# Gathers that add their rows to the loaded edge attributes, and edge attributes in four buffers

**Profiler page.** One profiled execution on the slowest core, in us unless ns is written; L12 is line 12 of the kernel. 1 busy time (PEld: TensorE's weight loads), 2 busy tenths in 40 slices (PEclk: granted clock), 3 DMA queues, 4 the chain that ended last, 5 costly groups with the idle time before them and its releaser, 6 DMA issues. The chain is left out here.

```text
span 2638.8 us, 36231 instructions
## 1 busy us (share of the span) xinstructions
PE 1882.1 (71%) x10110; PEld 1479.9 (56%) x10111; DVE 1234.1 (47%) x3939; ACT 802.6 (30%) x1670; POOL 1175.9 (45%) x1123
## 2 busy tenths in 40 slices
PE   3456666666666777777675989762429999999993
PEld 3344444444444454445444878652418888888883
DVE  7434454445454554545453444553315454445441
ACT  3111222222121222212221345632214444444441
POOL 1665666667666665665562000225751222222221
PEclk7766877778777888777787999555759999999997
DMA  6545555456455555545552700557932322232224
GB/s 218 199 155 176 178 174 189 165 173 203 156 182 177 194 182 177 177 162 177 167 179 95 235 0 0 174 164 188 264 90 41 48 47 45 44 48 44 44 48 114
DMA packets 186340, 362.47 MB, mean 137 GB/s; under 512 B 41376, under 2 KB 135581, under 8 KB 172807
## 3 DMA queue, kind: packets, MB, share of 16 engines
q1 hardware_dynamic: 99308, 199.22, 22.5%
q0 software_dynamic: 74144, 155.59, 22.5%
q10 hardware_dynamic: 12795, 6.60, 1.2%
HBM read 292.91 MB, written 74.69 MB: 139 GB/s over the span
## 5 line engine op out<-in xcount | busy, mean ns | idle before, releaser
L187 POOL DMA_INDIRECT gathered<-xn_rows,src_table x832 | 840.2, 1010 | 499.1 <-issue 257.3
L793 PE MATMUL bank<-edge_attr,dst_select 128*128 128x256 f32 x1664 | 569.1, 511 | 396.7 <-ACT edge_attr L721 233.1
L793 PEld LDWEIGHTS bank<-edge_attr,dst_select 128*128 128x128 f32 x1664 | 429.7, 265 | 532.1 <-ACT edge_attr L721 256.6
L1807 PE MATMUL bank<-rowsT_parts,expert_weights 128*128 128x256 f16 x3564 | 409.5, 274 | 10.2 <-issue 6.4
L1807 PEld LDWEIGHTS bank<-rowsT_parts,expert_weights 128*128 x3564 | 346.5, 98 | 59.4 <-issue 18.0
L1774 POOL DMA_INDIRECT output_rows<-expert_out,token_index x108 | 167.5, 1551 | 475.4 <-DVE token_index L1927 446.9
L623 DVE TENSOR_TENSOR edge_attr<-gathered,edge_attr 128x256 f32<-128x256 f32 x832 | 346.2, 417 | 0.7 <-issue 0.7
L612 DVE TENSOR_SCALAR dst_select<-iota_window,dst_partition 128x128 f32<-128x128 f32 x832 | 255.0, 307 | 133.5 <-DMA gathered<-xn_rows,src_table 87.8
L721 ACT ACTIVATE edge_attr<-edge_attr 128x2048 f32<-128x2048 f32 x104 | 198.2, 1906 | 343.1 <-DVE edge_attr L623 235.4
L633 DVE SCALAR_TENSOR_TENSOR node_sum<-bank,in_first_tile,node_sum 128x256 f32 x104 | 50.2, 482 | 534.1 <-remote 241.8
L1820 PE MATMUL bank<-expert_weights,gated_parts 128*128 x1836 | 209.3, 273 | 0.6 <-DVE gated_parts L1922 0.6
(11 more groups left out here) (274 smaller groups left out, 2058.8 us busy)
## 6 DMA issues: line engine op xcount, KB each, us to landing
edge_attr<-in_edge_attr SPq DMA_DIRECT2D x104, 1024.0 KB
dispatched_rows<-empty_row SPq DMA_DIRECT2D x2, 7410.0 KB, 36.1
rows<-dispatched_rows SPq DMA_DIRECT2D x55, 260.0 KB
gathered<-xn_rows,src_table POOLq DMA_INDIRECT x832
raw_weights<-in_L_ffn_w SPq DMA_DIRECT2D x16, 640.0 KB
out<-output_rows SPq DMA_DIRECT2D x1, 6250.0 KB, 22.0
rows_in<-xn_rows SPq DMA_DIRECT2D x48, 128.0 KB
rows_in<-in_x SPq DMA_DIRECT2D x48, 128.0 KB
```

The source lines that it names most:

```text
L187: pool.indirect_dma_start(out=k.GA[h][:, e, :], out_offset=None, in_=k.xn_d[:, :], in_offset=bass.IndirectOffsetOnAxis(ap=k.src[:, b, e:e ...
L793: last = pe.matmul(WINP[b % 2][:, 0:C], SEL[b % 3][:, e, :], EA[b % 3][:, e, :], start=e == 0, stop=e == EK - 1)
L1807: last = pe.matmul(bank[:, jj * TT:(jj + 1) * TT], w(e, wp, at + b * step, 128), X16[h][:, xp, b, :], start=n == 0, stop=n == 3 * CB - 1)
```

**Old kernel.**

| | before |
|---|---|
| median of 3 runs | 2,630.61 us (2,604.41 to 2,642.68) |
| the profiled execution | 2,640.58 us, span 2,638.8 us |
| busy in the span | TensorE 71%, VectorE 47%, GpSimd 45%, ScalarE 30% |
| gathers, first to last start | 71.1 to 1,404.9 us |
| TensorE clock over the span, share of full speed | 0.811 |

**Computes.**

```python
xn = _layernorm(x, axis=-1)
...
src, dst = (edge_index[0], edge_index[1])
msg = jax.nn.relu(x[src] + edge_attr)          # x is xn here; edges are sorted by dst
agg = jnp.zeros_like(x).at[dst].add(msg)
h = x + agg
```

**Patch.** The gathers write into the edge attribute buffers with an addition on the way, each after its block's load has landed. The gather buffers and the adds on VectorE are gone. There are four edge attribute buffers instead of three; the first two blocks are loaded already in the layer norm stage. ScalarE's relu waits for the gathers, VectorE builds the 0/1 matrices of the next block without waiting for gathers, and TensorE waits for the matrices, and for the evacuation of its PSUM bank, itself. Two more waits on TensorE (in the key and query passes) replace orderings that had followed from the adds.

```diff
@@ tables
-    k.GA = [k.sb(f"gathered{h}", [128, EK, C], F32, st) for h in range(2)]
-    k.g_in = [k.sem(f"gathered_in{h}") for h in range(2)]
+    k.EA = [k.sb(f"edge_attr{h}", [128, EK, C], F32, st) for h in range(2)]
+    k.g_in = [k.sem(f"gathered_in{h}") for h in range(NEA)]
+    k.ea_in = [k.sem(f"edge_attr_in{h}") for h in range(NEA)]
...
-def gather(k, pool, b, h):
-
+def load_edges(k, sp, b):
+
+    lo = LAST if b == NB - 1 else b * EB
+    sp.dma_start(k.EA[b % NEA][:, :, :], k.A["edge_attr_256"][lo:lo + EB, :].rearrange("(p k) c -> p k c", k=EK)).then_inc(k.ea_in[b % NEA], 16)
+
+
+def gather(k, pool, b):
+
+    pool.wait_ge(k.ea_in[b % NEA], 16 * (b // NEA + 1))
     for e in range(EK):
-        pool.indirect_dma_start(out=k.GA[h][:, e, :], out_offset=None, in_=k.xn_d[:, :],
-                                in_offset=bass.IndirectOffsetOnAxis(ap=k.src[:, b, e:e + 1], axis=0)).then_inc(k.g_in[h], 16)
+        pool.indirect_dma_start(out=k.EA[b % NEA][:, e, :], out_offset=None, in_=k.xn_d[:, :],
+                                in_offset=bass.IndirectOffsetOnAxis(ap=k.src[:, b, e:e + 1], axis=0),
+                                compute_op=ALU.add).then_inc(k.g_in[b % NEA], 16)
...
@@ layernorm_stage, sync
+            for b in range(2):
+                load_edges(k, sp, b)
...
@@ edge_mix_stage
-    EA = [sb(f"edge_attr{h}", [128, EK, C], F32, st) for h in three]
-    GA, g_in = k.GA, k.g_in
+    k.EA += [sb(f"edge_attr{h}", [128, EK, C], F32, st) for h in range(2, NEA)]
+    EA, g_in = k.EA, k.g_in
...
             def load(b):
-                if b >= 3:
-                    sp.wait_ge(win_full, b - 2)
-                lo = LAST if b == NB - 1 else b * EB
-                sp.dma_start(EA[b % 3][:, :, :], A["edge_attr_256"][lo:lo + EB, :].rearrange("(p k) c -> p k c", k=EK)).then_inc(ea_in[b % 3], 16)
+                if b >= NEA:
+                    sp.wait_ge(win_full, b - NEA + 1)
+                load_edges(k, sp, b)
...
             for b in range(1, NB):
-                if b >= 2:
-                    pool.wait_ge(added, b - 1)
-                gather(k, pool, b, b % 2)
+                gather(k, pool, b)
...
-            def select(b, e):
-                dve.tensor_scalar(SEL[b % 3][:, e, :], k.iota[:, :], k.dstp[:, b, e:e + 1], None, ALU.is_equal)
-
-            def add(b):
-                ea, ga = EA[b % 3], GA[b % 2]
-                dve.wait_ge(ea_in[b % 3], 16 * (b // 3 + 1))
-                dve.wait_ge(g_in[b % 2], 16 * EK * (b // 2 + 1))
-                if b > 1:
-                    dve.wait_ge(win_full, b - 1)
+            def select(b):
+                if b > 2:
+                    dve.wait_ge(win_full, b - 2)
                 for e in range(EK):
-                    if b + 1 < NB:
-                        select(b + 1, e)
-                    last = dve.tensor_tensor(ea[:, e, :], ga[:, e, :], ea[:, e, :], ALU.add)
-                last.then_inc(added, 1)
+                    last = dve.tensor_scalar(SEL[b % 3][:, e, :], k.iota[:, :], k.dstp[:, b, e:e + 1], None, ALU.is_equal)
+                last.then_inc(selected, 1)
...
             for b in range(NB):
-                add(b)
+                if b + 1 < NB:
+                    select(b + 1)
...
             def relu(b):
-                act.wait_ge(added, b + 1)
-                act.activation(EA[b % 3][:, :, :], EA[b % 3][:, :, :], ACT.Relu).then_inc(relu_done, 1)
+                act.wait_ge(g_in[b % NEA], 16 * EK * (b // NEA + 1))
+                act.activation(EA[b % NEA][:, :, :], EA[b % NEA][:, :, :], ACT.Relu).then_inc(relu_done, 1)
...
             def scatter(b):
+                pe.wait_ge(selected, b + 1)
                 pe.wait_ge(relu_done, b + 1)
+                if b >= 2:
+                    pe.wait_ge(evac, b - 1)
...
```

More of the change, by code:

```diff
@@ L24 @@
 NC = N // CH
+NEA = 4
 EB = 1024
@@ L334, in _ @@
             pool.wait_ge(xn_st, 16 * (NG + 1))
-            gather(k, pool, 0, 0)
+            gather(k, pool, 0)
         @block.vector
@@ L532, in edge_mix_stage @@
     STRAY = k.psum[7]
-    ea_in = [sem(f"edge_attr_in{h}") for h in three]
     xt_in = [sem(f"rows_in_{h}") for h in two]
     r_out = [sem(f"residual_out{h}") for h in two]
-    added, relu_done, win_full, evac = (sem(n) for n in (
-        "edges_added", "relu_done", "window_full", "window_added"))
+    selected, relu_done, win_full, evac = (sem(n) for n in (
+        "edges_selected", "relu_done", "window_full", "window_added"))
     kp_full, kb_done, k2_done, rs_done, k4_done, kv_used = (sem(n) for n in (
@@ L584, in store @@
                 sp.dma_start(k.r_d[t * NP:t * NP + v, :], RT[t % 2][0:v, :]).then_inc(r_out[t % 2], 16)
-            load(0)
-            load(1)
+            for b in range(2, NEA - 1):
+                load(b)
             for b in range(NB):
-                if b + 2 < NB:
-                    load(b + 2)
+                if b + NEA - 1 < NB:
+                    load(b + NEA - 1)
                 if is_tile(b - P1):
@@ L697, in residual @@
                 dve.tensor_tensor(RT[h][0:v, :], RT[h][0:v, :], QV[t % 3][0:v, C:2 * C], ALU.add).then_inc(r_done, 1)
-            for e in range(EK):
-                select(0, e)
+            select(0)
             for b in range(NB):
-                add(b)
+                if b + 1 < NB:
+                    select(b + 1)
                 if b > 0:
@@ L790, in scatter @@
             def scatter(b):
+                pe.wait_ge(selected, b + 1)
                 pe.wait_ge(relu_done, b + 1)
+                if b >= 2:
+                    pe.wait_ge(evac, b - 1)
                 for e in range(EK):
-                    last = pe.matmul(WINP[b % 2][:, 0:C], SEL[b % 3][:, e, :], EA[b % 3][:, e, :], start=e == 0, stop=e == EK - 1)
+                    last = pe.matmul(WINP[b % 2][:, 0:C], SEL[b % 3][:, e, :], EA[b % NEA][:, e, :], start=e == 0, stop=e == EK - 1)
                 last.then_inc(win_full, 1)
@@ L797, in keys @@
                 v, h = rows_of(t), t % 2
+                if t >= 2:
+                    pe.wait_ge(kb_done, t - 1)
                 for c in range(CB):
@@ L849, in mixed @@
                     pe.wait_ge(stray_out, 1)
+                if t >= 2:
+                    pe.wait_ge(r_done, t - 1)
                 for c in range(CB):
```

**Forecast.** The prediction took GpSimd to bound the edge stage, with the DMA engines nearly full too; the freed wait of up to 230 us is used up, the stage grows 63 us on a 2,640.6 us span: 2,690 us, between 2,430 and 2,830.

**Effect.** Change in run time: +7.8%.

| | before | after |
|---|---|---|
| median of 10 runs each | 2,627.52 us (2,604.41 to 2,654.28) | 2,828.49 us (2,826.81 to 2,831.14) |
| span of the profiled execution | 2,638.8 us | 2,826.1 us |
| start of the last gather | 1,404.9 us | 1,614.7 us |
| start of the next stage's first load | 1,446.1 us | 1,637.0 us |

The changed kernel is slower: the ratio is 1.0782, with a 95% interval of 1.0743 to 1.0821. The first fence has the changed kernel's page: three of the forty-slice lines, and of part 5 the gathers and the relu that waits for them. Columns are those of the earlier trace rows.

What follows compares the result with a forecast made beforehand.

Steps and rivals of the forecast that it cites:

- A dearer gather: Edge stage: each gather that adds would cost GpSimd more, an estimated 1,376 ns against the plain gather's 1,010 ns.
- 366 ns more on GpSimd: Addition's price per edge-stage gather, from adding against plain scatter into HBM (1,551 against 1,185 ns); 63 us more in all.
- the forecast stage of 1,402 us: Edge stage on GpSimd: 832 gathers at an estimated 1,376 ns with 0.31 us between issues, instead of 1,339 us.
- If it costs the whole 1,551 ns of the adding scatter, 2,820 us.: Slow case for the edge stage's adding gathers: each takes 1,551 ns, kernel 2,820 us; slower by over 2% had 0.47.
- GpSimd and the DMA engines would both be nearly full: Edge stage: gathers take GpSimd 1,402 us, transfers hold the DMA engines 12.7 us a block, 1,325 us for 104 blocks.
- up to 230 us of the path goes: Edge stage: GpSimd's 230.1 us wait for VectorE's adds to free a gather buffer would be taken away.
- about 2,400 us: Kernel time if adding gathers cost GpSimd no more than plain, stage 1,098 us; faster by over 2% had 0.30.

**Why the prediction was wrong.**

The main cause: an indirect DMA that adds takes GpSimd 1,548 ns, the plain gather of the kernel before took 1,010 ns, and the edge stage is 832 of them on one engine. With 0.31 us between issues that is 1,549 us, with no other wait worth naming; before, instructions, gaps and waits together were 1,339 us. The kernel went from 2,627.52 to 2,828.49 us. Two runs on one chip show it: with only the addition left out of the gathers (so that the edge attributes are missing from the sum) a gather took 953 ns and the kernel 2,640.66 us, and with the addition kept but the rows halved to 512 bytes the kernel took 2,830.86 us, at 1,549 ns a gather.

- "A dearer gather", and slower in sum: right, on the forecast's own grounds. The direction came from the rows of the adding scatter, which stood in the same profile in a later stage.
- "366 ns more on GpSimd", so 1,376 ns a gather and 63 us more for the stage: this is the step that failed. The 366 ns were the difference between the adding and the plain scatter (1,551 less 1,185 ns), put on top of the plain gather's 1,010 ns. Measured were 538 ns more. What carries over from the scatter is its whole price: 1,548 ns into SBUF, 1,551 ns into HBM. The 172 ns missing, times 832, are 143 of the 147 us that the forecast stage of 1,402 us was short. The base was off besides: the 1,010 ns hold the slowdown under VectorE's adds, which the change takes away (949 ns without an add beside the gather, 1,135 with one), so that over an undisturbed gather the addition costs some 600 ns (1,548 less 949).
- The prediction had the right instruction as its other case: "If it costs the whole 1,551 ns of the adding scatter, 2,820 us." That the kernel's 2,828.49 us lies so near is in part luck. By the forecast's own sum, 832 times 1.86 us is 1,548 us, 209 more than 1,339, and on 2,640.6 us that makes some 2,850. The kernel came out lower because 18.9 us were given back after the last gather and 3.6 us in the later stages. In the same way the forecast of 2,690 us is some 14 us less than 2,640.6 and 63.
- The Trainium skill, "DMA: Bandwidth & Descriptors", section "SWDGE vs HWDGE vs iDMA", says that for a DMA issued from GpSimd software on that engine computes the bytes of the descriptors. The trace fits this in that the price is GpSimd's and does not go by the bytes moved: 1,549 ns with 512 bytes a row, 1,548 ns with 1,024, at the same 128 rows. The number of rows was not varied, and no run shows what the software does more for an addition. The Trainium skill, the same page, section "Rules for kernel authors", has accumulating DMAs issued from GpSimd; no run here tried another engine.
- That "GpSimd and the DMA engines would both be nearly full": for the DMA engines too high, and not the limit. 12.7 us a block was forecast, at 141 engine-us per MB; measured were 111 per MB, and 75% of 16 engines over a block of 14.8 us is 11.1 us. Halving the bytes of the gathers brought that queue's share from 49.2% to 29.6% and the time did not move.
- That with the wait for the adds "up to 230 us of the path goes": the wait went, but in the kernels with plain gathers another took its place, and so the way to "about 2,400 us" with cheap additions was not open. A third gather buffer for the kernel before left 265.5 us of that wait and 2,663.85 us, against 2,660.31 us beside it. With overwriting gathers and no adds at all, GpSimd waited 296.6 us for loads instead and the kernel took 2,640.66 us. Behind both waits stand matmul results that come late: a load waits for the matmuls that read its buffer, and in that kernel one load was issued 13 us after the end of the last matmul's record; the adds stand on VectorE behind sums that wait for matmuls, 534.1 us in all in the kernel before. With half of the edge matmuls left out the kernel before took 2,559.0 us, and with seven eighths left out the kernel with overwriting gathers took 2,587.64 us (the unchanged kernel beside them 2,649.49 and 2,651.62), so the number of edge matmuls is a small part of it. What delays the results is not settled.

So the stage had two paces in the kernel before: GpSimd's instructions and gaps without waits, 832 times 1.32 us or some 1,100 us, and a second one behind TensorE's results at about 1,335 us, which set the time. The change raised the first to 1,549 us, above the second. The second is read from three kernels with plain gathers whose last gathers start close together, at 1,404.9 us in the kernel before, at 1,403.8 with overwriting gathers and at 1,419.6 with a third gather buffer; its cause is not shown.

**What to carry to other kernels.**

Before work is moved into a DMA that GpSimd issues, price its instruction by the whole duration of the same kind of DMA elsewhere in the profile, not by a difference between two others, and multiply by the count if that engine is the pace. A wait that the profile puts down to an engine may only hand on that engine's own wait: follow it one releaser further, to what held back the adds or the loads, before its length goes into a sum. Half-size rows are a quick test of whether a gather is paid by instruction or by byte.

**What the hardware showed beyond that.**

The addition also changed how rows travel. The addition brings 96 more packets for each gather of 128 rows (154,016 against 74,144 on the queue for the same 155.59 MB), and with rows of 512 bytes the adding gathers make the same 154,016. Apart from packets of 4 bytes, that queue's packets from 400 to 1,200 us are all of 4,096 bytes in the kernel before, which is four rows, of 1,024 in the changed kernel and of 512 with half rows: here a row with an addition is a packet of its own. How much of the dearer instruction comes from the addition itself, and how much from 128 packets in place of 32, no run tells apart.

The plain gather takes longer while VectorE adds. Its shortest and longest were 942 and 1,312 ns with the adds on VectorE, mean 1,010: the 274 gathers during which an add ran took 1,135 ns on average, the other 558 took 949. With the adds gone and the gathers overwriting, the mean was 953.

The changed kernel is slower but steadier: its ten runs lie within 4.3 us, those of before within 50 us. That fits a stage paced by 832 instructions of nearly fixed length instead of by TensorE's late results: with the addition left out of the gathers the ten runs lie within 45 us again, and with half rows and the addition four runs within 5 us. No run was made to show it by itself.
